# Attention stacks dealt over all 128 partitions, with q zero in the other head's lanes

## The chip, the core and the metric

The kernel runs on one core of a Trainium2 chip. The core has a matrix engine (TensorE, PE in the rows; its weight loads are PEld), a vector engine (DVE), a scalar engine (ACT), GpSimd (POOL), a queue of its own for DMA issues (SyncE, SP) and 16 DMA engines. The metric is the device time of one execution in microseconds; lower is better.

## The reference

A gated cross-attention block followed by a mixture of experts, all in float32. x and ctx have shape (8, 128, 256): eight batches, 128 channels, 256 positions. Cut to what matters here:

```python
q, k, v = Wq @ layernorm(x) + bq, Wk @ ctx + bk, Wv @ ctx + bv      # per batch: (128, 256)
q, k, v = (a.reshape(8, 16, 8, 256) for a in (q, k, v))            # 16 heads of 8 channels
dot = einsum('bhdt,bhds->bhts', q, k) / sqrt(8)
mask = target_mask * source_mask
dot = mask * dot - (1 - mask) * 1e6
out = einsum('bhts,bhds->bhdt', softmax(dot) * mask, v)
x = x + tanh(g_xattn) * out
# then a router picks 6 of 64 experts for each token, each expert is silu(t W1) W2,
# a shared expert is added, and x = x + tanh(g_ffn) * (routed + shared)
```

## The kernel before

**Accuracy and stacks.** The head products need float32 accuracy from the faster fp32r products. So q and k, already masked, are split into a "high" part that fp32r holds exactly and a "low" rest, and one product is made over a stack of rows: for q the rows are high, low, high, low (8 channels each) and for k high, low, low, high, 32 rows in all, then four mask rows, then, in q, two rows with the negative row maximum. A first product over 36 rows (`AROWS`) gives the scores whose maximum DVE takes; a second over 38 rows (`BROWS`), with q and k exchanged and the maximum inside, gives the transposed scores that ACT turns into exponentials. Each batch has a stack `q_st` and a stack `k_st` of 128 partitions x 8 x 256: the even heads on partitions 0 to 37, the odd heads on partitions 64 to 101. There are three buffers of each, so batch b uses buffer b mod 3.

**How a stack is made.** Eight projections (`project`, line 1067; j even is k, j odd is q, two batches each) go through DVE (`full`, line 801), ACT (`high`, line 665) and DVE or POOL (`low`, line 553 and 806). `send_parts(j)` writes high and low to DRAM (line 369: six DMAs for k, four for q). `load_stacks(b)` reads them back into the stack with 12 DMAs: four of q (line 395) and four of k (line 396) of 16 rows each, two mask rows for q (line 399) and two for k (line 401). `send_max(b)` writes the row of maxima, high and low, into the q stack with four DMAs (line 409). All of these stand in SP's program in one order written out by hand: mask rows, sends 0 and 1, stacks 0 and 1, sends 2 and 3, stack 2, the shared expert's weights, sends 4 to 7, then for each batch its maxima and, from batch 1 on, the stack two batches ahead, which first waits until the second products of the batch that used the buffer are done (line 385).

**The pipeline.** A loop over steps a issues work on PE, DVE and ACT; step a takes head a mod 16 of batch a // 16, so a batch is 16 steps. At each step PE makes the first product of one head (line 1152, two matmuls of 256 columns into one of three PSUM banks) and DVE reduces it (line 907). From step 24 on, every second step has a second product for a pair of heads (line 1170, four matmuls of 256 columns), ACT's exponential (line 711), and every fourth step the product with v for four heads (line 1186; 32 columns of weights each, eight matmuls, two records each). In between come transposes, the attention output, the second layer norm, the router, and POOL's `ranks` (line 345) and `dispatch` (six indirect DMAs, line 570). The remaining projections hang at steps 2, 6, 10 and 14 (`fulls_at`). ACT zeroes the 16 blocks of `slots` by DMA at the steps of `blanks_at` (line 684); `place` of batch 0, at step 70, waits for them all.

**After it.** Routing of the last batches, the shared expert, 66 expert tiles whose weights SP loads in a ring of eight (line 433), and a weighted sum over six experts, part of it on PE with an identity (line 1320).

Of the kernel before, what the change touches and what calls it, by code (L numbers as in the profile page):

```python
# [5 lines left out]
def build_gated_block(nc, x, ctx_in, mask, g_xattn, g_ffn, wq, bq, wk, bk, wv, bv, gate, w_a, w_b, sgu, sd, out):  # L6
# [8 lines left out]
    P = 128  # L15
    B, T = x.shape[1], x.shape[2]
    H, D = 16, 8
# [16 lines left out]
    MROW = 4 * D  # L34
    AROWS = MROW + 4
    BROWS = AROWS + 2
# [6 lines left out]
    with es:  # L43
# [9 lines left out]
        mask_rows = nc.dram_tensor("mask_rows", [B, 10, T], F32).ap()  # L53
# [23 lines left out]
        mask_hl = sb("mask_hl", [B, 10, T], F32R)  # L77
# [54 lines left out]
        s_h = sb("s_h", [P, SC, NT])  # L132
        s_th = sb("s_th", [P, 2, 512])
        with ExitStack() as late:
            y6 = late.enter_context(nc.sbuf_tensor("y6", [P, B, K, T], F32))
        with ExitStack() as attention:
            q_st, k_st = [None] * 3, [None] * 3
            for n in (2, 0, 1):
                for name, st in (("q_st", q_st), ("k_st", k_st)):
                    st[n] = attention.enter_context(nc.sbuf_tensor(f"{name}{n}", [P, HP, T], F32R))  # L140
# [16 lines left out]
        def ps(name, banks):  # L157
# [9 lines left out]
        ld_w, ld_wv, ld_small, ld_mask, ld_gate, ld_shared = [sem(n) for n in (  # L167
            "ld_w", "ld_wv", "ld_small", "ld_mask", "ld_gate", "ld_shared")]
        ld_x, ld_ctx, ld_bc = [[sem(f"{n}{i}") for i in range(2)] for n in ("ld_x", "ld_ctx", "ld_bc")]
        ident_done, v_proj, lows_p = sem("ident_done"), sem("v_proj"), sem("lows_p")  # L170
        consts = sem("consts")
        dv = sem("dv")
# [87 lines left out]
        MAX_IN = 16 * 4  # L260
# [20 lines left out]
        blanks_at = {LAG + 4 + 2 * n: n for n in range(E // 4)}  # L281
# [72 lines left out]

        @block.sync
        def _(sp):
# [5 lines left out]
            def send_parts(j):  # L362
                parts, n = (q_parts if j % 2 else k_parts), j // 2

                def send(t, at):
                    for half in range(2):
                        dst = parts[2 * n:2 * n + 2, half, at, :, :].rearrange("b p t -> p b t")
                        src = t[half * HALF:half * HALF + HALF, j % RB, :].bitcast(F32)
                        sp.dma_start(dst, src.rearrange("p (b t) -> p b t", b=2)).then_inc(parts_out[j], 16)  # L369

                sp.wait_ge(highs, j + 1)
                send(high, 0)
                if j % 2 == 0:
                    send(high, 2)
                sp.wait_ge(*low_done(j))
                send(low, 1)

            def load_stacks(b):
                s, use = b % 3, stack_in[b % 3]
                if b == 0:  # L380
                    sp.wait_ge(aug_out, 16)
                sp.wait_ge(parts_out[b // 2 * 2], PARTS_OUT[0])
                sp.wait_ge(parts_out[b // 2 * 2 + 1], PARTS_OUT[1])
                if b >= 3:
                    sp.wait_ge(b_done, 8 * (b - 2))
                flatq = q_st[s][:, :, :].bitcast(F32).rearrange("p h t -> p (h t)")
                flatk = k_st[s][:, :, :].bitcast(F32).rearrange("p h t -> p (h t)")
                masks = mask_rows[b].rearrange("r (o t) -> r o t", o=1)
                for half in range(2):
                    at = half * HALF  # L390
                    qp = q_parts[b, half].rearrange("l (d h) t -> (l d) (h t)", h=HP)
                    kp = k_parts[b, half].rearrange("l (d h) t -> (l d) (h t)", h=HP)
                    for u in range(2):
                        row = at + 2 * D * u
                        sp.dma_start(flatq[row:row + 2 * D, :], qp).then_inc(use, 16)  # L395
                        sp.dma_start(flatk[row:row + 2 * D, :], kp[D * u:D * u + 2 * D, :]).then_inc(use, 16)  # L396
                for half in range(2):
                    at = half * HALF + MROW
                    sp.dma_start(q_st[s][at:at + 4, :, :].bitcast(F32),
                                 masks[0:4].to_broadcast([4, HP, T])).then_inc(use, 16)  # L400
                    sp.dma_start(k_st[s][at:at + 6, :, :].bitcast(F32),
                                 masks[4:10].to_broadcast([6, HP, T])).then_inc(use, 16)

            def send_max(b):
                sp.wait_ge(nm_done, 2 * (b + 1))
                for half in range(2):
                    for hl in range(2):
                        row = half * HALF + AROWS + hl
                        sp.dma_start(q_st[b % 3][row:row + 1, :, :].bitcast(F32),
                                     nm[half * HP:half * HP + HP, b % 2, hl, :].bitcast(F32)).then_inc(max_in, 16)  # L410

            sp.wait_ge(aug, 5)
            sp.dma_start(mask_rows, mask_hl[:, :, :].bitcast(F32)).then_inc(aug_out, 16)
            send_parts(0)
            send_parts(1)
            load_stacks(0)
            load_stacks(1)
            send_parts(2)
            send_parts(3)
# [3 lines left out]
            for j in range(FULLS, B):  # L423
                send_parts(j)
# [37 lines left out]
            sp.wait_ge(b_done, NP - 16)  # L462
            for e in range(4):
                load_weights(Ex(0, e))
            sp.wait_ge(b_done, NP)
            for e in range(4, WR):
# [898 lines left out]
```

## Time and profile before

| | |
|---|---|
| median of 3 runs | 476.97 us (476.54 to 487.14) |
| the profiled execution | 476.83 us; 475.1 us from first to last instruction (the span) |
| busy share of the span | PE 80%, DVE 49%, POOL 39%, ACT 36% |
| mean granted clock of TensorE | 0.776 |
| chain that ended last, by engine | PE 50%, DMA 21%, SP's queue 13%, DVE 7% |
| DMA | 83.55 MB, 176 GB/s over the span |

The profile counts an engine as busy while one of its instructions runs; register, semaphore and DMA-issuing instructions are not counted. The granted clock is a share of 2.4 GHz: 1.00 is that, 0.50 is 1.2 GHz. The chain of waits is followed back from the last instruction: at each point to what released it, or to the instruction before it on its engine; SPq is SP's queue of DMA issues. The table by stretch gives for a stretch of time the busy time of each engine with its count of instructions, the clock and what the DMA engines did. Matmul records end by a model, so a busy PE need not be PE at its peak.

### The profile page before, as it was taken

To read this page: it belongs to the slowest core of one execution; us is meant where nothing else is said; L and a number is where in the kernel's file an instruction comes from. 1 tells how busy PE (TensorE), PEld (TensorE's weight loads), DVE (VectorE), ACT (ScalarE), POOL (GpSimd) and SP (SyncE) were. 2 spreads that over 40 slices of the span, in tenths; PEclk is the share of its full clock that TensorE was granted. 3 is DMA by queue.
4 is the path that set the end of the run, shared out by engine and by line. 5 is a ranking of instruction groups with operands and counts; after the bars stand their busy time and mean duration, and the time that the engine had idled before them with its cause. 6 is when DMAs were issued, how large, how long until landed. Compare 5 with 4: busy or idle time off the path is not lost.

```text
span 475.1 us, 8286 instructions
## 1 busy us (share of the span) xinstructions
PE 380.2 (80%) x2339; PEld 267.6 (56%) x2339; DVE 233.6 (49%) x660; ACT 171.2 (36%) x348; POOL 183.1 (39%) x250
## 2 busy tenths in 40 slices
PE   1427912998869999999989487799999999999526
PEld 0114602665546666656544343699888887888425
DVE  3715921645746565656435356344444443444256
ACT  1110101543534343534446001155454554554243
POOL 4141300000606464555648863145444444444400
PEclk9865955555855555555799969999999999999959
DMA  7698595796908191821055123189999999998096
GB/s 251 161 131 157 94 175 194 249 239 217 223 20 139 37 134 42 125 51 48 28 173 170 51 81 106 34 240 278 276 297 290 293 279 275 287 287 252 31 380 239
DMA packets 48685, 83.55 MB, mean 176 GB/s; under 512 B 8983, under 2 KB 36096, under 8 KB 47624
## 3 DMA queue, kind: packets, MB, share of 16 engines
q1 hardware_dynamic: 33008, 58.41, 51.1%
q0 software_dynamic: 5568, 13.16, 8.9%
q10 hardware_dynamic: 10080, 11.62, 8.0%
q8 instruction: 15, 0.25, 0.2%
q14 instruction: 14, 0.11, 0.1%
HBM read 54.59 MB, written 30.67 MB: 179 GB/s over the span
## 4 chain that ended last, share of the span: by engine, by line
PE 50%; DMA 21%; SPq 13%; DVE 7%; issue 4%; POOL 2%; ACT 1%; DVEq 1%; ACTq 0%; POOLq 0%
PE b L1186 9%; DMA rows<-slots 8%; PE b L1152 8%; PE score L1278 8%; SPq L369 5%; PE score L1170 4%; DMA k_st<-mask_rows 4%; PE score L1287 4%; PE b L1287 4%; DMA q_parts<-low 3%; DMA y<-routed 3%; PE b L1268 3%; PE b L1113 2%; SPq L395 2%; SPq L396 2%
## 5 line engine op out<-in xcount | busy, mean ns | idle before, releaser
L907 DVE TENSOR_REDUCE mx<-b 128x2 f32<-128x512 f32 x128 | 82.6, 685 | 74.7 <-PE b L1152 74.1
L711 ACT ACTIVATE probs<-score 128x1024 f32<-128x1024 f32 x64 | 64.7, 1025 | 98.1 <-PE score L1170 97.9
L603 POOL DMA_INDIRECT routed<-y_sb,s_idx x66 | 64.2, 972 | 84.2 <-ACT y_sb L736 63.9
L1152 PE MATMUL b<-k_st,q_st 36*128 36x256 f32 x256 | 70.3, 453 | 20.0 <-DMA k_st<-mask_rows 19.8
L1152 PEld LDWEIGHTS b<-k_st,q_st 36*128 36x128 f32 x256 | 49.9, 294 | 50.4 <-issue 30.8
L1170 PE MATMUL score<-q_st,k_st 38*128 38x256 f32 x256 | 56.6, 410 | 19.3 <-DMA q_st<-nm 19.3
L1278 PE MATMUL score<-xe,w_sb 128*88 128x128 f32 x528 | 68.7, 273 | 1.2 <-ACT xe L723 1.2
L1278 PEld LDWEIGHTS score<-xe,w_sb 128*88 128x88 f32 x528 | 63.7, 156 | 7.3 <-issue 1.6
L1016 DVE SCALAR_TENSOR_TENSOR hs<-th,score 88x256 f32<-88x256 f32 x66 | 27.5, 417 | 69.8 <-ACT th L730 67.2
L570 POOL DMA_INDIRECT slots<-xn,slot_u x48 | 47.9, 998 | 30.0 <-DVE slot_u L869 15.6
L1170 PEld LDWEIGHTS score<-q_st,k_st 38*128 38x128 f32 x256 | 43.9, 289 | 22.6 <-DMA q_st<-nm 19.6
L1186 PE MATMUL b<-probs,v_pad 128*32 128x256 f32 x512 | 54.1, 564 | 0.0
L730 ACT ACTIVATE th<-score 88x256 f32<-88x256 f32 x66 | 25.1, 380 | 31.2 <-PE score L1278 31.1
L1287 PE MATMUL score<-w_sb,hs 88*128 88x256 f32 x132 | 34.6, 384 | 0.9 <-DVE hs L1016 0.2
L1287 PE MATMUL b<-w_sb,hs 88*128 88x256 f32 x132 | 34.1, 380 | 0.1
L723 ACT ACTIVATE xe<-b 128x256 f32<-128x256 f32 x66 | 24.9, 378 | 16.4 <-PE b L1268 15.3
L1268 PE MATMUL b<-ident,rows 128*128 128x128 f32 x132 | 26.8, 285 | 3.4 <-DMA rows<-slots 2.3
L1186 PEld LDWEIGHTS b<-probs,v_pad 128*32 128x32 f32 x512 | 17.4, 144 | 18.5 <-issue 15.7
L559 POOL TENSOR_SCALAR v_pad<-vals,mask_c 128x128 f32<-128x128 f32 x16 | 9.6, 613 | 47.3 <-PE b L1186 47.2
L587 POOL TENSOR_TENSOR rstd<-var,neg_half 128x1 f32<-128x1 f32 x8 | 4.6, 573 | 52.4 <-DVE var L914 52.4
L1287 PEld LDWEIGHTS score<-w_sb,hs 88*128 88x128 f32 x132 | 22.4, 190 | 4.2 <-issue 1.8
L1287 PEld LDWEIGHTS b<-w_sb,hs 88*128 88x128 f32 x132 | 22.4, 190 | 2.2 <-DVE hs L1016 0.5
(160 smaller groups left out, 445.9 us busy)
## 6 DMA issues: line engine op xcount, KB each, us to landing
w_sb<-in_w_a SPq DMA_DIRECT2D x66, 324.0 KB
rows<-slots SPq DMA_DIRECT2D x66, 134.0 KB, 6.5
slots<-prod ACTq DMA_DIRECT2D x16, 536.0 KB, 4.7
y<-routed SPq DMA_DIRECT2D x8, 768.0 KB, 9.3
q_st<-q_parts SPq DMA_DIRECT2D x32, 128.0 KB
k_st<-k_parts SPq DMA_DIRECT2D x32, 128.0 KB
w_sb<-in_w_b SPq DMA_DIRECT2D x66, 44.0 KB
k_parts<-high SPq DMA_DIRECT2D x16, 128.0 KB, 7.2
```

The costliest lines, as they stand in the source:

```text
L570: pool.indirect_dma_start(out=slots, out_offset=bass.IndirectOffsetOnAxis(ap=slot_u[:, b, k:k + 1], axis=0), in_=xn[:, b, :], in_offset=No ...
L603: pool.indirect_dma_start(out=routed, out_offset=bass.IndirectOffsetOnAxis(ap=s_idx[:, e.r:e.r + 1], axis=0), in_=y_sb[:, e.r % 4, :], in_ ...
L711: act.activation(probs[:, p % 4, 0:1024], score[p % 2][:, :], ACT.Exp, scale=1.0 / ROOT).then_inc(exp_done, 1)
L730: act.activation(th[:, e.r % 2, :], bank[3 + e.r % 2][0:IC, 0:2 * P], ACT.Tanh, scale=0.5).then_inc(th_done, 1)
L907: dve.tensor_reduce(mx[:, b % 2, :, h % 2 * HP + h // 2], bank[a_bank[a]].rearrange("p (c s) -> p c s", c=TC), AX.X, ALU.max).then_inc(max ...
L1016: dve.scalar_tensor_tensor(hs[:, e.r % 2, :, :].rearrange("p c n -> p (c n)"), th[:, e.r % 2, :], 1.0, bank[3 + e.r % 2][0:IC, 0:2 * P], A ...
L1152: last = mm(bank[a_bank[a]][:, c * T:(c + 1) * T], q_st[b % 3][at:at + AROWS, h // 2, c * P:(c + 1) * P], k_st[b % 3][at:at + AROWS, h // ...
L1170: last = mm(score[p % 2][:, o:o + T], k_st[b % 3][at:at + BROWS, h // 2, c * P:(c + 1) * P], q_st[b % 3][at:at + BROWS, h // 2, :], start= ...
L1186: last = mm(bank[6][32 * i:32 * i + 32, 0:T], v_pad[:, b % 2, c, 4 * g + i, :], pr[:, i % 2, c, :], start=(c == 0), stop=(c == TC - 1))
L1268: last = tr(bank[7 * (e.r % 2)][:, k * P:(k + 1) * P], rows[:, e.r % 4, k * P:(k + 1) * P], ident[:, :])
L1278: last = mm(bank[3 + e.r % 2][0:IC, c * P:(c + 1) * P], w1_sb[:, e.r % WR, k, c * IC:(c + 1) * IC], xe[:, e.r % 2, k, :], start=(k == 0), ...
L1287: last = mm(bank[5 + e.r % 2][:, 0:T], hs[:, e.r % 2, c, :], w2_sb[0:IC, e.r % WR, c, :], start=(c == 0), stop=(c == 1))
```

## The change

1. A stack's rows are dealt over all 128 partitions. Row r of a group of 16 goes to partition 8 r + lane; lanes 0 and 1 hold the even heads' rows, 2 and 3 the odd heads', lane 4 the mask rows, and two rows at the end the maxima. k of both heads stands side by side in one column range, so `k_st` keeps 8 x 256 columns; `q_st` gets 16 x 256, a range for each head, and is zero in the lanes of the other head. The unused lanes of k are 1.0.
2. The first product runs over 126 rows, the second over 128. The second takes both heads of a pair in one moving operand: two matmuls of 512 columns instead of four of 256. The row of maxima is two DMAs instead of four.
3. The zeros and ones are written once for each of the three buffers: DVE `q_st0`, ACT `q_st1`, POOL `q_st2` and the three `k_st`. The mask rows go to DRAM in two steps, the second repeating each row eight times.
4. In the head of the program, ACT's queue sends q of j = 1 and loads the q part of stacks 0 and 1; several of its first loads come later, `mask_b` first. The wait for `mask_r` leaves DVE.
5. `blanks_at` runs from step 6 every four steps instead of from 28 every two. The first eight experts' weights are asked for when batch 6's second products are done, instead of four at batch 5's and four at the end. Some SBUF tensors change places.

```diff
-    MROW = 4 * D
-    AROWS = MROW + 4
-    BROWS = AROWS + 2
+    LANES = 8
+    MASK_LANE = 4
+    AROWS = P - 2
...
-        blanks_at = {LAG + 4 + 2 * n: n for n in range(E // 4)}
+        blanks_at = {6 + 4 * n: n for n in range(E // 4)}
...
+        def q_lane(s, lane, u, lo=0, hi=2 * D):
+            heads = q_st[s][:, :, :].bitcast(F32).rearrange("p h t -> p (h t)")
+            return heads[LANES * lo + lane:LANES * hi:LANES, u * HP * T:(u + 1) * HP * T]
+
+        def k_lane(s, lane, lo=0, hi=2 * D):
+            return k_st[s][:, :, :].bitcast(F32).rearrange("p h t -> p (h t)")[LANES * lo + lane:LANES * hi:LANES, :]
...
+        def load_q(eng, b):
+            eng.wait_ge(parts_out[b // 2 * 2 + 1], PARTS_OUT[1])
+            for u in range(2):
+                qp = q_parts[b, u].rearrange("l (d h) t -> (l d) (h t)", h=HP)
+                for n in range(2):
+                    eng.dma_start(q_lane(b % 3, 2 * u + n, u), qp).then_inc(stack_in[b % 3], 16)
...
+            def load_masks(b):
+                s, use = b % 3, stack_in[b % 3]
+                if b < 3:
+                    sp.wait_ge(zeroed[b], 2)
+                sp.wait_ge(aug_out, 32)
...
+                for u in range(2):
+                    sp.dma_start(q_lane(s, MASK_LANE, u, 4 * u, 4 * u + 4), rows_q).then_inc(use, 16)
+                    sp.dma_start(k_lane(s, MASK_LANE, 4 * u, 4 * u + 4), rows_k).then_inc(use, 16)
...
             def load_stacks(b):
...
+                load_masks(b)
+                load_k(b)
+                load_q(sp, b)
...
+            for j in range(2):
+                higher(j)
+            send_parts(act, 1)
+            act.dma_start(mask_bc[:, 2 * T:B * T], flat_mask[:, 2 * T:B * T].to_broadcast([P, (B - 2) * T])).then_inc(ld_bc[1], 16)
+            act.dma_start(w_sb[:, 2, :], wv).then_inc(ld_wv, 16)
+            act.dma_start(bv_sb[:, :], bv.to_broadcast([P, P])).then_inc(ld_wv, 16)
+            for b in range(2):
+                act.wait_ge(zeroed[b], 2)
+                load_q(act, b)
...
                     for c in range(TC):
-                        last = mm(bank[a_bank[a]][:, c * T:(c + 1) * T], q_st[b % 3][at:at + AROWS, h // 2, c * P:(c + 1) * P],
-                                  k_st[b % 3][at:at + AROWS, h // 2, :], start=True, stop=True)
+                        last = mm(bank[a_bank[a]][:, c * T:(c + 1) * T],
+                                  q_st[b % 3][0:AROWS, h % 2 * HP + h // 2, c * P:(c + 1) * P],
+                                  k_st[b % 3][0:AROWS, h // 2, :], start=True, stop=True)
...
+                    heads = q_st[b % 3][:, :, :].rearrange("p (u h) t -> p u h t", u=2)
                     for c in range(TC):
-                        for i in range(2):
-                            o, at = (i * TC + c) * T, i * HALF
-                            last = mm(score[p % 2][:, o:o + T], k_st[b % 3][at:at + BROWS, h // 2, c * P:(c + 1) * P],
-                                      q_st[b % 3][at:at + BROWS, h // 2, :], start=True, stop=True)
+                        last = mm(score[p % 2][:, c * 2 * T:(c + 1) * 2 * T].rearrange("p (u t) -> p u t", u=2),
+                                  k_st[b % 3][:, h // 2, c * P:(c + 1) * P], heads[:, :, h // 2, :], start=True, stop=True)
```

PE in the pipeline, first batch's second products, before (the name left of the arrow is the PSUM bank; size is of the output, and x2 or x4 the number of matmuls):

```order
L1152 MATMUL b7<-k_st1,q_st1 128x256 x2
L1152 MATMUL b0<-k_st1,q_st1 128x256 x2
L1170 MATMUL score1<-q_st0,k_st0 128x256 x4
L1152 MATMUL b1<-k_st1,q_st1 128x256 x2
L1152 MATMUL b7<-k_st1,q_st1 128x256 x2
L1170 MATMUL score0<-q_st0,k_st0 128x256 x4
```

The same place of the changed program:

```order
L1183 MATMUL b7<-k_st1,q_st1 128x256 x2
L1183 MATMUL b0<-k_st1,q_st1 128x256 x2
L1201 MATMUL score1<-q_st0,k_st0 128x512 x2
L1183 MATMUL b1<-k_st1,q_st1 128x256 x2
L1183 MATMUL b7<-k_st1,q_st1 128x256 x2
L1201 MATMUL score0<-q_st0,k_st0 128x512 x2
```

The order is the same; the second product of a pair has half as many matmuls of twice the columns.

SP's queue in the head, before, from the mask rows to the first rows of stack 0:

```order
L413 DMA mask_rows<-mask_hl 8x2560
L369 DMA k_parts<-high 64x2x256 x4
L369 DMA k_parts<-low 64x2x256 x2
L369 DMA q_parts<-high 64x2x256 x2
L369 DMA q_parts<-low 64x2x256 x2
L395 DMA q_st0<-q_parts 16x2048
L396 DMA k_st0<-k_parts 16x2048
```

The changed program, from the mask rows to the first mask loads of stack 0:

```order
L428 DMA mask_small<-mask_hl 8x2048
L430 DMA mask_rows<-mask_small 512x1x256
L373 DMA k_parts<-high 64x2x256 x4
L373 DMA k_parts<-low 64x2x256 x2
L404 DMA q_st0<-mask_rows 4x2048
L405 DMA k_st0<-mask_rows 4x2048
```

These two rows come four times, twice for each of the first two stacks, and behind them the queue goes on:

```order
L412 DMA k_st0<-k_parts 16x2048 x4
L412 DMA k_st1<-k_parts 16x2048 x4
L373 DMA k_parts<-high 64x2x256 x4
L373 DMA k_parts<-low 64x2x256 x2
L373 DMA q_parts<-high 64x2x256 x2
L373 DMA q_parts<-low 64x2x256 x2
```

The mask loads of both stacks now stand ahead of the rows of k, and the q rows are gone from this queue. They are on ACT's, between its first two "high" and its next two:

```order
L685 ACTIVATE high<-full 128x512 x2
L373 DMA q_parts<-high 64x2x256 x2
L373 DMA q_parts<-low 64x2x256 x2
L690 DMA mask_bc<-in_mask 128x1536
L691 DMA w_sb<-in_wv 128x128
L692 DMA bv_sb<-in_bv 128x128
L387 DMA q_st0<-q_parts 16x2048 x4
L387 DMA q_st1<-q_parts 16x2048 x4
L696 DMA g_sb<-in_g_xattn 128x1
L697 DMA g_sb<-in_g_ffn 128x1
L698 DMA gate_sb<-in_gate 128x128
L685 ACTIVATE high<-full 128x512 x2
```

Before, ACT's queue held the first loads alone and then four "high" one after the other.

## Rows read from the trace of the kernel before

**Rows 1.** The page's slices of 11.9 us: TensorE's granted clock, in tenths.

```profile
PEclk9865955555855555555799969999999999999959
```

**Rows 2.** Table by stage: stretch, length, busy us of each engine, clock, DMA share, GB/s.

```profile
core 0: us, PE busy (x) PEld busy (x) DVE busy (x) ACT busy (x) POOL busy (x), PEclk, DMA share, GB/s
...
38.90:60.80 21.90, 20.77 (x84) 13.11 (x84) 19.28 (x32) 2.89 (x5) 5.07 (x4) 0.73 0.69 125
60.80:80.20 19.40, 0.11 (x3) 0.04 (x2) 1.01 (x2) 0.00 (x0) 0.00 (x0) 0.50 0.90 214
...
171.55:195.90 24.35, 24.07 (x151) 14.88 (x153) 14.75 (x32) 10.20 (x14) 13.25 (x21) 0.50 0.52 86
...
231.50:262.10 30.60, 28.04 (x226) 14.14 (x225) 12.18 (x33) 16.71 (x25) 18.70 (x28) 1.00 0.46 139
```

**Rows 3.** Chain of waits, head of the program: start us, us, what.

```profile
2.84 5.81 DMA mask_r<-in_mask
...
19.68 0.62 SPq L369
...
20.34 2.37 DMA q_parts<-low
...
23.64 0.42 SPq L395
...
40.42 12.56 DMA q_parts<-low
...
78.19 1.93 DMA q_st<-nm
```

**Rows 4.** Table by stretch, as rows 2: four stretches with one kind of work.

```profile
57.50:60.50 3.00, 3.00 (x12) 2.54 (x12) 3.00 (x6) 0.00 (x0) 0.00 (x0) 0.50 1.10 120
...
310.00:440.00 130.00, 126.39 (x858) 111.14 (x856) 57.04 (x245) 66.26 (x184) 59.57 (x62) 1.00 1.01 278
460.00:463.00 3.00, 3.00 (x8) 2.37 (x9) 2.17 (x6) 2.07 (x6) 0.00 (x0) 0.50 1.02 424
464.00:470.00 6.00, 6.00 (x29) 5.09 (x29) 5.03 (x11) 3.15 (x8) 0.00 (x0) 1.00 0.87 330
```

**Rows 5.** Groups of instructions, PE, from 460 to 470 us: busy us, mean ns.

```profile
L1320 PE MATMUL b<-y,ident 128*128 128x256 f32 x35 | 10.1, 447 | 13.5 <-ACT y L765 13.5
```

**Rows 6.** Table by stretch for line 907 alone: DVE's reduces, clock, DMA.

```profile
80.20:231.50 151.30, 66.81 (x103) 0.53 0.55 122
122.69:128.94 6.25, 3.84 (x6) 1.00 1.08 232
...
171.55:181.82 10.27, 3.87 (x6) 0.50 0.76 129
```

**Rows 7.** Chain of waits in the pipeline.

```profile
84.58 1.86 PE b L1186 x16
86.44 0.73 PE b L1152 x4
87.17 0.43 PE score L1170 x4
...
93.73 0.21 PE b L1152
...
249.50 1.00 PE b L1186 x16
```

**Rows 8.** Instructions in order of time, POOL: start us, us, engine, line, what.

```profile
7.88 1.81 POOL L534 MEMSET v_pad<- 128x2048 f32 x1
...
173.64 0.97 POOL L570 DMA_INDIRECT slots<-xn,slot_u  x1 [0.30 <-issue]
...
288.97 0.97 POOL L570 DMA_INDIRECT slots<-xn,slot_u  x1 [0.30 <-issue]
```

**Rows 9.** Table by stretch, as rows 2: the first stack loads.

```profile
24.00:38.00 14.00, 2.16 (x9) 1.62 (x7) 1.77 (x4) 1.35 (x3) 4.84 (x6) 0.62 1.05 121
```

**Rows 10.** Chain of waits at the fourth batch's stack.

```profile
94.48 0.35 SPq L395
...
101.21 9.23 DMA k_st<-mask_rows
...
110.49 0.58 PE b L1152
```

More of the change, by code:

```diff
@@ L138, in build_gated_block @@
             for n in (2, 0, 1):
-                for name, st in (("q_st", q_st), ("k_st", k_st)):
-                    st[n] = attention.enter_context(nc.sbuf_tensor(f"{name}{n}", [P, HP, T], F32R))
+                for name, st, heads in (("q_st", q_st, H), ("k_st", k_st, HP)):
+                    st[n] = attention.enter_context(nc.sbuf_tensor(f"{name}{n}", [P, heads, T], F32R))
+        s_h = sb("s_h", [P, SC, NT])
+        s_th = sb("s_th", [P, 2, 512])
         w_sb2 = sb("w_sb2", [P, WR, W1 + 2 * T])
@@ L171, in build_gated_block @@
         consts = sem("consts")
+        zeroed = [sem(f"zeroed{n}") for n in range(3)]
+        zero_col = sem("zero_col")
         dv = sem("dv")
@@ L353, in build_gated_block, with send_parts, send @@
         flat_mask = mask.rearrange("(o b) t -> o (b t)", o=1)
+        def q_lane(s, lane, u, lo=0, hi=2 * D):
[3 more added lines that the diff above has]
+            return k_st[s][:, :, :].bitcast(F32).rearrange("p h t -> p (h t)")[LANES * lo + lane:LANES * hi:LANES, :]
+        def send_parts(eng, j):
+            parts, n = (q_parts if j % 2 else k_parts), j // 2
+            def send(t, at):
+                for half in range(2):
+                    dst = parts[2 * n:2 * n + 2, half, at, :, :].rearrange("b p t -> p b t")
+                    src = t[half * HALF:half * HALF + HALF, j % RB, :].bitcast(F32)
+                    eng.dma_start(dst, src.rearrange("p (b t) -> p b t", b=2)).then_inc(parts_out[j], 16)
+            eng.wait_ge(highs, j + 1)
+            send(high, 0)
+            if j % 2 == 0:
+                send(high, 2)
+            eng.wait_ge(*low_done(j))
+            send(low, 1)
+        def load_q(eng, b):
[4 more added lines that the diff above has]
+                    eng.dma_start(q_lane(b % 3, 2 * u + n, u), qp).then_inc(stack_in[b % 3], 16)
         @block.sync
@@ L360, in _ @@
             sp.dma_start(w_sb[:, 1, :], wq).then_inc(ld_w, 16)
[L362 to L376, printed above, removed]
@@ L387, in load_stacks @@
[L387 to L396, printed above, removed]
@@ L405, in send_max @@
                 sp.wait_ge(nm_done, 2 * (b + 1))
[L406 to L419, printed above, removed]
+                for hl in range(2):
+                    sp.dma_start(q_st[b % 3][AROWS + hl:AROWS + hl + 1, :, :].bitcast(F32),
+                                 nm[:, b % 2, hl, :].bitcast(F32)).then_inc(max_in, 16)
+            sp.wait_ge(aug, 4)
+            sp.dma_start(mask_small, mask_hl[:, :, :].bitcast(F32)).then_inc(aug_out, 16)
@@ L523, in _ @@
             pool.sem_inc(ident_done, 1)
+            for s in range(2):
+                pool.memset(k_st[s][:, :, :].bitcast(F32), 1.0).then_inc(zeroed[s], 1)
             deviation(0, 0, 2)
@@ L647, in _ @@
         def _(act):
+            act.dma_start(mask_b[:, :], mask).then_inc(ld_mask, 16)
             act.dma_start(b_sb[:, 0:1], bk).then_inc(ld_small, 16)
@@ L665, in higher @@
                 act.activation(high[:, j % RB, :], full[:, j % RB, :], ACT.Copy).then_inc(highs, 1)
-            for j in range(FULLS):
+            for j in range(2):
[7 more added lines that the diff above has]
+                load_q(act, b)
+            act.dma_start(g_sb[:, 0:1], g_xattn.to_broadcast([P, 1])).then_inc(ld_wv, 16)
+            act.dma_start(g_sb[:, 1:2], g_ffn.to_broadcast([P, 1])).then_inc(ld_wv, 16)
+            act.dma_start(gate_sb[:, :, :], gate).then_inc(ld_gate, 16)
+            for j in range(2, FULLS):
                 higher(j)
```

84 lines of the change are left out of this document (43 added, 41 removed).

## The prediction

> **What bounds the kernel now.** I read the page's slices first, then a table by stage. The slices [rows 1] show the clock that TensorE was granted: half speed in most of the first half of the span, full speed in most of the second. The table [rows 2] gives the stages: from 38.9 us the first 24 heads in 21.9 us, then 19.4 us in which PE does 0.11 us of work while the DMA engines are 0.90 busy, then the attention pipeline to 231.5, where PE is 24.07 of every 24.35 us busy at clock 0.50. From 231.5 on the clock is 1.00 or near it, and the change hardly touches that part.
>
> So two things count. In the head it is SP's list of DMA issues: the chain of waits goes through SP nearly all the way from 19.7 to 78.2 us [rows 3], with one wait of 12.56 us for a landing, and the second product (into score) starts only when the rows of maxima, last in that list, are in. In the pipeline it is PE at half clock: a batch is 16 steps, and for one batch DVE works 14.75, POOL 13.25 and ACT 10.20 of the 24.35 us [rows 2].
>
> **Why the clock is low.** With 36-row products alone PE is busy 3.00 of 3.00 us at clock 0.50 [rows 4]. The pipeline, 99% busy, is at 0.50 too [rows 2]. The experts, whose products have 88 and 128 rows, run at 1.00 with PE 97% busy [rows 4]. So time busy does not raise the clock; rows in use seem to. Zeros in the operands do not seem to hold it down: the last sums multiply by the identity, 128 rows with one entry per column that is not zero, and in them the clock rose from 0.50 to 1.00 [rows 4, 5]. The changed products use 126 and 128 rows, with half or more of q being zeros. I take it that the clock goes to 1.00 in the pipeline.
>
> **The pipeline, summed.** A stretch of six steps that happened to get the full clock took 6.25 us; the same six of a later batch took 10.27 [rows 6]. 24.35 x 6.25 / 10.27 gives 14.8 us a batch for the old products at full clock. The new ones cost more. In the chain a single product of 256 columns adds 0.21 us at half clock, but four of the second kind add 0.43 [rows 7]: two heads stream at a time, one on the upper rows and one on the lower. Full rows end that. Two heads then cost 4 x 0.21 = 0.85 for the first product and as much for the second (two products of 512 columns): 1.71, and with 0.15 of filling 1.86 us, against 0.73 + 0.43 = 1.16 now [rows 7]. At full clock I take 0.85 + 0.15 = 1.0. PE's other work in a batch is 24.07 - 8 x 1.16 = 14.8 us; the value products went from 1.86 to 1.00 when the clock rose [rows 7], a factor of 0.54, which leaves 8.0. With eight pairs that is 8 x 1.0 + 8.0 = 16.0 us of PE a batch. POOL's round is 13.25 of work [rows 2] and six gaps of 0.30 between its dispatches [rows 8], 15.1; DVE's work is 14.75. Engines this close wait for one another, so I take 16.5 us a batch, between 15.6 and 19. The 103 steps that are left once the second product runs [rows 6] then take 106, and I add 4 for the clock's rise and for late stacks: 110 instead of 151.3.
>
> The Trainium skill (TensorE: Matmul & The Clock Gate, Part 3) advises the opposite of this edit: products over few rows should sit in distinct row groups and run concurrently, since few rows take as long as all. The trace agrees that they overlap [rows 7]; by that rule alone the edit only loses, and gives the time of the first rival below.
>
> **The head, summed.** From the mask rows to the first batch's maxima SP issues 83 DMAs now: 1 + 10 + 24 + 10 + 12 + 2 + 20 + 4. After the change it is 2 + 6 + 16 + 10 + 12 + 2 + 20 + 2 = 70; 4 sends and 8 loads of q go to ACT's queue. A send takes 0.62 us there and a stack load 0.42 [rows 3]; I take 0.35 for a mask load. Going through it: mask rows are ready by about 10 (mask_r, which landed after 5.81 us [rows 3], is no longer waited for), the first k sends are out by 16, eight mask loads by 19, eight k loads by 23. ACT meanwhile sends q, issues three loads and the eight q loads, and is free for the next "high" at about 25.5, so SP's ten sends of j = 2 and 3 run from 26 to 33. Twelve loads of stack 2, with a landing of 2.4 as at the first such wait [rows 3], end at 40; then 2 loads, 20 sends of 0.65 (54) and two rows of maxima (55.5) that land in 1.9 [rows 3]: 57.5. I add 2.5 for full queues and take 60 instead of 80.2; with the old landing wait of 12.56 it would be 70. PE is not late: its first heads come at about 28, and 24 of them take 22 us [rows 2].
>
> Landings get faster, since a stack load now reaches 16 partitions eight apart instead of 16 neighbours. With little but stack loads in flight the DMA engines were 1.05 busy at 121 GB/s [rows 9]; the experts' loads over all partitions gave 278 at 1.01 [rows 4]. Two stacks (2.4 MB) then take some 9 us, not the 16 of now.
>
> **Edits taken at nothing.** The memsets: POOL's 1.81 us for 2048 elements [rows 8] makes 3.6 for the first two k stacks and 5.4 for the third pair, ahead of rstd values; DVE's and ACT's 4096 elements cost 3.6 at that rate, and 5.1 at the 0.64 that DVE took for 512 in a reduce [rows 6]. They lie beside the first loads, of which the last that matters landed at 8.65 [rows 3]; without that cover 2 to 5 us would show, and 1 of them is in the 10 above. The second mask DMA (0.5 MB) lies beside the k sends. The zeroing of slots, 16 x 536 KB, spreads over steps 6 to 66 instead of 28 to 58; it is issued up to four steps before place needs it, so 0 to 3 us can show, inside the 4. The first expert weights come while 40 us of routing are still ahead of their use.
>
> **The tail.** After the last head, twelve pairs of second products at full clock cost about 0.2 us more each: 2 us.
>
> **Sum.** The last head ends at 60 + 110 = 170 instead of 231.5: -61.5 + 2 = -59.5. The profiled execution took 476.8 us (span 475.1 and 1.7 around it), 0.1 below the median of 476.97, so 476.8 - 59.5 = 417.3. With 57.5 and 15.6 a batch it is 405; with 17.2 and 8 of stalls, 426. POOL sets a floor: its eight rounds start at about step 52 (88 us) and need 8 x 15.1 = 121 and up to 1 each of waiting, so dispatch ends at 209 to 217 at best, against 290 now [rows 8], which is 396 to 404.
>
> **Rivals.**
> *The clock stays at half; slower.* Each pair of heads then costs 1.86 instead of 1.16, 5.6 a batch: 24.35 + 5.6 = 29.9. 103 steps take 193 and end at 253: 476.8 + 21.5 + 2 = 500. It turns slower where a batch takes over 26.3 us, (229.5 - 60) / 103 x 16. For it: no row here shows this kind of product with all rows in use. Against it: [rows 4, 5]. Chance 0.08. The Trainium skill (TensorE: Matmul & The Clock Gate, Part 1) says that the gate follows how busy PE has been; by that a PE that is 99% busy has its full clock already, and more rows change nothing. This trace disagrees: 0.50 at 99% [rows 2].
> *The stacks come late.* A stack may load only when the second products of three batches back are done, ten steps ahead of its use: 10.3 us at the new pace. At batch 3 it took from 94.5 to 110.4, 16 us, with zeroing in the same queues [rows 10]. Each stack that is still that slow stalls 5.7 us; two to four do: 429 to 440. For it: zeroing now lies beside more loads; against it: the spread rows [rows 4, 9]. Chance 0.14.
> *The head does not shrink.* Five zeroings, 2.7 MB, now fall into the stretch in which the DMA engines were 0.90 busy [rows 2]. The second product then starts at 74, and the time is 431. Chance 0.10.
>
> **Chances.** The forecast, 405 to 426 us around 417, has 0.64; the three rivals hold 0.32, and 0.04 is for faster still. The range 402 to 446 takes in the forecast's bounds and the second and third rival and leaves out the first. About 2% (9.5 us) is what a measurement of this kernel can tell from no change: faster than 467 is 0.92, within it 0.02, slower 0.06, the last two both from the first rival.
>
> **What would show it.** Clock near 1.00 from about 65 to 170 us; 103 reduces at about 1.03 us a step; four first products in about 0.5 us; value products at 1.00; the first second product near 60; waits for a stack under 3 us each. Clock 0.50 with PE full would refute the main step; full clock with steps of 1.3 us would mean POOL, DVE or the stacks; a start after 70, the DMA queues.

## The result: 432.98 us, in the upper part of the range

The changed kernel takes 432.98 us (median of 4 runs, 428.97 to 433.94), beside 477.45 us for the kernel before on the same chip: a ratio of 0.9058, 95% interval 0.8983 to 0.9134. The forecast was 417.3 with a range of 402 to 446. The time lies outside the 405 to 426 to which the prediction gave 0.64, and inside the range only because that took in the prices of the second and third rival (429 to 440 and 431). The kernel is faster for the reason given, the clock, but the gain is 44.5 us and not 59.5, and the clock alone did not bring it, as the experiments show. The profiled execution took 432.2 us (span 430.5).

The page's slices of 10.8 us of the changed kernel, TensorE's granted clock and the DMA engines' share, which answer to [rows 1]:

```profile
PEclk9855976988989999999986899999999999999759
DMA  7698994564633515018312222999999999996296
```

The long stretch of 5s is gone. From the second product's start in the seventh slice to the last head in the eighteenth, what is left below 9 is the 6 of the seventh slice, the 8s of the ninth and tenth and the 8 of the twelfth, which the experiments take up. The table by stage of the changed kernel, with the columns of [rows 2]:

```profile
41.70:61.50 19.80, 16.25 (x81) 11.12 (x80) 19.80 (x35) 2.90 (x5) 7.47 (x8) 0.93 1.00 314
61.50:69.40 7.90, 0.01 (x1) 0.02 (x1) 0.04 (x1) 0.00 (x0) 0.00 (x0) 0.50 0.70 192
69.40:135.18 65.78, 57.57 (x427) 37.39 (x427) 43.14 (x87) 34.95 (x47) 16.96 (x25) 0.89 0.52 159
...
152.49:169.79 17.30, 16.50 (x135) 10.22 (x133) 14.05 (x32) 10.27 (x15) 13.25 (x21) 1.00 0.38 118
```

The first line holds the first 24 heads, the second the time in which PE waits for the second product to start (7.9 us, 19.4 before), the third the first 55 of the 103 steps that then follow (a batch is 16 steps), the last one an undisturbed batch: 17.3 us at clock 1.00 instead of 24.35 at 0.50. DVE's reduces in the pipeline (length, busy us and count, clock, DMA share, GB/s), the answer to the first of [rows 6]:

```profile
69.40:187.20 117.80, 66.83 (x103) 0.94 0.43 132
```

So of the time that went, 10.8 us lie ahead of the second product's start (69.4 instead of 80.2) and 33.5 in the 103 steps (117.8 instead of 151.3). Behind the last head the two kernels agree: 430.5 - 187.2 = 243.3, and 475.1 - 231.5 = 243.6 before.

SP's issues in the head of the changed kernel, in order of time (start us, us, queue, line, what, count): L373 is a send of parts, L404 and L405 load mask rows, L412 and L387 k and q of a stack, L424 sends the rows of maxima.

```profile
30.07 2.59 SPq L373 DMA_DIRECT2D k_parts<-high  x4
...
35.32 1.27 SPq L373 DMA_DIRECT2D q_parts<-low  x2
36.69 0.63 SPq L404 DMA_DIRECT2D q_st<-mask_rows  x1
...
40.44 2.42 SPq L412 DMA_DIRECT2D k_st<-k_parts  x4
42.90 2.49 SPq L387 DMA_DIRECT2D q_st<-q_parts  x4
...
47.07 3.24 SPq L373 DMA_DIRECT2D k_parts<-high  x4
...
58.07 4.13 SPq L373 DMA_DIRECT2D k_parts<-high  x4
...
64.86 1.63 SPq L373 DMA_DIRECT2D q_parts<-low  x2
66.54 1.22 SPq L424 DMA_DIRECT2D q_st<-nm  x2
```

The chain of waits goes through this list up to the rows of maxima, and shows further on what a stall looks like (start us, us, what):

```profile
28.92 1.16 ACT high L685 x2
30.08 0.63 SPq L373
...
67.18 2.17 DMA q_st<-nm
69.39 1.22 PE score L1201 x2
```

```profile
90.55 4.12 DMA q_st<-q_parts
...
94.71 0.79 PE b L1183 x2
95.50 0.85 PE score L1201 x2
```

From 90.55 on the fourth batch's stack is what PE waits for, and its next products (0.85 us for two of 512 columns, 0.47 at full clock, at 153.73 below) run at half clock.

### The profile page after: what moved, and what is told of

Read it like the earlier page. It is cut to its first block, busy times and chain, and to the rows that moved or that the text cites. A ratio compares the mean times of both kernels' runs of the same rounds, so it can differ in the third digit from the quotient of the medians.

```text
span 430.5 us, 8023 instructions
## 1 busy us (share of the span) xinstructions
PE 341.4 (79%) x2211; PEld 245.3 (57%) x2211; DVE 232.3 (54%) x659; ACT 175.3 (41%) x349; POOL 193.3 (45%) x255
## 4 chain that ended last, share of the span: by engine, by line
PE 43%; DMA 21%; DVE 13%; SPq 12%; issue 4%; POOL 2%; ACTq 2%; ACT 1%; DVEq 1%; POOLq 0%
DMA rows<-slots 9%; PE score L1309 8%; PE b L1217 5%; SPq L373 5%; PE b L1183 5%; DVE mx L939 5%; PE score L1201 5%; PE score L1318 4%; PE b L1318 4%; DMA y<-routed 3%; PE b L1299 3%; PE b L1145 3%; SPq L412 2%; DMA routed<-y_sb,s_idx 2%; SPq L387 2%
## 5 line engine op out<-in xcount | busy, mean ns | idle before, releaser
L1183 PE MATMUL b<-k_st,q_st 126*128 126x256 f32 x256 | 60.6, 337 | 10.9 <-DMA q_st<-q_parts 7.1
L1183 PEld LDWEIGHTS b<-k_st,q_st 126*128 126x128 f32 x256 | 41.6, 202 | 32.4 <-DVE mx L939 18.3
L1201 PE MATMUL score<-q_st,k_st 128*128 128x512 f32 x128 | 43.8, 427 | 8.8 <-DMA q_st<-nm 8.8
L1217 PE MATMUL b<-probs,v_pad 128*32 128x256 f32 x512 | 36.0, 401 | 0.0
L1201 PEld LDWEIGHTS score<-q_st,k_st 128*128 128x128 f32 x128 | 21.1, 201 | 10.3 <-DMA q_st<-nm 9.1
L1217 PEld LDWEIGHTS b<-probs,v_pad 128*32 128x32 f32 x512 | 13.7, 112 | 18.1 <-issue 10.1
L349 POOL TENSOR_SCALAR mask_bc<-iota_e,xn 128x64 f32<-128x64 f32 x42 | 20.3, 507 | 0.7
```

The lines of the kernel that those rows point to most:

```text
L1183: last = mm(bank[a_bank[a]][:, c * T:(c + 1) * T], q_st[b % 3][0:AROWS, h % 2 * HP + h // 2, c * P:(c + 1) * P], k_st[b % 3][0:AROWS, h // ...
L1201: last = mm(score[p % 2][:, c * 2 * T:(c + 1) * 2 * T].rearrange("p (u t) -> p u t", u=2), k_st[b % 3][:, h // 2, c * P:(c + 1) * P], head ...
L1217: last = mm(bank[6][32 * i:32 * i + 32, 0:T], v_pad[:, b % 2, c, 4 * g + i, :], pr[:, i % 2, c, :], start=(c == 0), stop=(c == TC - 1))
```

## Experiments

Twelve runs in four groups; kernels of one group ran on one chip and share its runs of the kernel before. The first group holds the changed kernel itself, as a measure.

> The changed kernel itself once more, as the measure for the three runs beside it. Every theory: 429 to 434 us; second product's first row at 69.4 us of the span, first of the per-head products at 40.6.

It took 430.38 us, a ratio of 0.8995 (0.894 to 0.905); second product at 68.0, first of the per-head products at 39.1 (the reduce).

### Rows without the rest, and the rest without rows

The old layout, queues and order, with zeros in the unused rows; the second product is changed in the same way, and the six buffers are zeroed once, ahead of their first loads:

```diff
-                        last = mm(bank[a_bank[a]][:, c * T:(c + 1) * T], q_st[b % 3][at:at + AROWS, h // 2, c * P:(c + 1) * P],
-                                  k_st[b % 3][at:at + AROWS, h // 2, :], start=True, stop=True)
+                        last = mm(bank[a_bank[a]][:, c * T:(c + 1) * T], q_st[b % 3][0:P, h // 2, c * P:(c + 1) * P],
+                                  k_st[b % 3][0:P, h // 2, :], start=True, stop=True)
```

> The kernel before, with its stacks, its queues and its sends, but both products read all 128 partitions of the stacks (the unused ones hold zeros, written once). Both heads of a pair are summed in each product, so the scores are other numbers; the instructions keep their count and the columns they stream. My theory (the rows in use give TensorE its clock): granted clock 0.9 to 1.0 between the second product's start and the last head instead of 0.50, that start at about 80 as before, and a time of 435 to 447. Rival (the clock hangs on something else, as the order of the work): clock 0.50 there, a time of 477 or more; 500 if the pairs of heads no longer overlap.

Measured: 474.19 us, a ratio of 0.9744 (0.9661 to 0.9827). The clock rose, the time hardly fell. Three batches by stage:

```profile
139.17:162.15 22.98, 18.87 (x149) 13.46 (x149) 14.25 (x31) 10.26 (x14) 11.94 (x17) 0.87 0.55 90
162.15:184.21 22.06, 17.79 (x150) 13.15 (x150) 14.26 (x32) 10.25 (x14) 13.62 (x22) 0.89 0.57 96
184.21:207.39 23.18, 18.64 (x151) 13.51 (x151) 14.25 (x31) 10.25 (x14) 13.52 (x21) 0.87 0.55 90
```

PE's busy time falls from 24.07 to some 18.4 a batch, but a batch takes 22.7 us: PE now stands still. The chain of waits says for what (L398 and L399 are stack loads):

```profile
146.67 0.33 SPq L398
...
149.81 0.42 SPq L399
...
151.33 9.95 DMA k_st<-mask_rows
161.32 0.80 PE b L1160 x2
```

All twelve loads are issued in 5 us, and the last lands 9.95 us later. The DMA queues of a stretch of those loads (packets, MB, time as a share of 16 engines), first here from 147 to 156 us, then in the changed kernel from 127 to 137:

```profile
q1 hardware_dynamic: 291, 1.09, 92.9%
```

```profile
q1 hardware_dynamic: 256, 1.02, 34.6%
```

16 engines x 9 us x 0.929 are 134 engine-us for 1.09 MB of a stack that lies on 16 neighbouring partitions a load, against 16 x 10 x 0.346 = 55 for 1.02 MB of one dealt over every eighth partition: some 2.3 times the engine time for about the same bytes. The first figure has some packets of mask rows in it, the second none; the packets of 8 KB in these two windows, in both kernels rows of q and k read from the same layout in DRAM, took 0.97 us each on the mean (128 of them) and 0.43 (125). So my expectation of 435 to 447 failed: rows give the clock, as I said, but at that pace the old stacks arrive late in every batch, and behind the waits the clock falls again (0.87). In the pipeline that is 151.3 us before, 141.9 with rows alone, 117.8 in the changed kernel. The 103 reduces with rows alone:

```profile
84.51:226.40 141.89, 67.39 (x103) 0.87 0.58 129
```

From this kernel to the changed one more differs than the loads (the width of the second product, the order on the queues, the zeroing). The loads are what PE waits for (16.4 us in the four batches from 115.64 to 207.39), and the zeroing was tried by itself further down; the other two were not.

The other way round, the changed kernel with products over a quarter of the rows:

```diff
-   q_st[b % 3][0:AROWS, h % 2 * HP + h // 2, c * P:(c + 1) * P], k_st[b % 3][0:AROWS, h // 2, :]
+   q_st[b % 3][0:32, h % 2 * HP + h // 2, c * P:(c + 1) * P], k_st[b % 3][0:32, h // 2, :]
...
-   k_st[b % 3][:, h // 2, c * P:(c + 1) * P], heads[:, :, h // 2, :]
+   k_st[b % 3][0:32, h // 2, c * P:(c + 1) * P], heads[0:32, :, h // 2, :]
```

> The changed kernel, but both products read partitions 0 to 31 only, which leaves out three quarters of the contraction, the maxima among them. Loads, sends and order are as in the changed kernel. My theory: the granted clock goes back to 0.50 in the row of products; a batch goes from 17.3 to 28 to 31 us, and the time to 485 to 505, which prices what the kernel would cost had the zeros not counted. Rival (the width of the second product or the order gives the clock): clock 1.00, 17.3 us a batch, 430 to 435.

Measured: 500.49 us, a ratio of 1.0293 (1.0235 to 1.035), beside the 500 that the prediction gave to the rival of the half clock. That the two agree so well is in part luck: the second product starts at 72.3 and not 60, and the 103 steps take 178.4 us (72.3 to 250.7) and not 193. A batch by stage, and the chain in it:

```profile
178.16:207.10 28.94, 28.94 (x134) 17.14 (x133) 14.95 (x33) 10.30 (x14) 13.23 (x20) 1.00 0.22 72
```

```profile
208.42 1.15 PE b L1183 x4
209.57 0.85 PE score L1201 x2
210.43 1.86 PE b L1217 x16
```

PE is busy without a gap, and the sixteen value products take 1.86 us, what they take at 0.50 in [rows 7]; with all rows in use they take 1.00:

```profile
153.73 0.47 PE score L1201 x2
154.20 1.00 PE b L1217 x16
```

The 1.00 in the clock column needs a word. This trace holds no record of the clock before 261.8 us, where a rise is noted, and the column prints full speed where there is none. I ran the kernel once more for such records:

> The products over partitions 0 to 31 once more, which leaves out three quarters of the contraction, for a profile with records of the granted clock in the row of products, which the first one lacks before 261 us. My theory: 0.50 there, 28.9 us a batch, about 500 us. Rival: 1.00, so that something other than the clock doubles the durations.

It took 505.97 us, and again the first record is a rise, at 258.7 us, behind the last head. So the half clock of this kernel is read from durations of an unchanged instruction and from a first record that is a rise, not from a record of 0.50.

The two kernels together show that rows in use, zeros among them, make the difference. They do not show that few rows rule the full clock out: the kernel before had it from 122.69 to 128.94 us [rows 6], while its products over 36 and 38 rows ran, and no run says what let it rise there.

### Why the head is 9 us longer than forecast

First the wait that the changed kernel's list of waits shows for PE before its first heads (us, times, longest):

```profile
PE b L1106 <- DMA g_sb<-in_g_ffn: 16.2, 1, 16.2
```

The loads of g had moved behind the eight q loads on ACT's queue. Putting them ahead again:

```diff
             act.dma_start(bv_sb[:, :], bv.to_broadcast([P, P])).then_inc(ld_wv, 16)
+            act.dma_start(g_sb[:, 0:1], g_xattn.to_broadcast([P, 1])).then_inc(ld_wv, 16)
+            act.dma_start(g_sb[:, 1:2], g_ffn.to_broadcast([P, 1])).then_inc(ld_wv, 16)
             for b in range(2):
                 act.wait_ge(zeroed[b], 2)
                 load_q(act, b)
-            act.dma_start(g_sb[:, 0:1], g_xattn.to_broadcast([P, 1])).then_inc(ld_wv, 16)
-            act.dma_start(g_sb[:, 1:2], g_ffn.to_broadcast([P, 1])).then_inc(ld_wv, 16)
```

> Only the three small loads of the gates g_xattn, g_ffn and the router's gate move, from behind the eight q loads on ACT's queue to ahead of them. In the profile of the changed kernel the loads of g start at 27.24 and land at about 38.9, and TensorE stands 16.2 us for them before the first per-head product at 40.6. My theory (SP's list and its sends set when the second product starts, not the first product): the first per-head product comes at 32 to 34 us, the second product still starts at 68 to 70, the time is that of the changed kernel within 2 us. Rival (the late first product is what delays the whole row): the second product starts at 61 to 63 and the time falls by 6 to 8 us.

433.1 us, a ratio of 0.8988 (0.8907 to 0.9069): no change, as expected, with the second product at 69.1. But the first heads did not come at 32 to 34. The chain shows another wait in place of the one removed:

```profile
26.90 10.32 DMA k_st<-k_parts
37.36 1.62 PE b L1183 x6
```

The stacks of the first two batches land 10 us after their last issue in this kernel, whatever PE does before, and the first reduce comes at 38.2. Now the other end, the rows of maxima behind SP's 20 sends:

```diff
             def send_max(b):
                 sp.wait_ge(nm_done, 2 * (b + 1))
-                for hl in range(2):
+                for hl in range(2 if b else 0):
...
+                        if b == 0:
+                            act.wait_ge(nm_done, 2)
+                            for hl in range(2):
+                                act.dma_start(q_st[0][AROWS + hl:AROWS + hl + 1, :, :].bitcast(F32),
+                                              nm[:, 0, hl, :].bitcast(F32)).then_inc(max_in, 16)
```

> Only the two sends of batch 0's negative maxima move from SP's queue, where they stand behind 20 sends of parts that end at 66.5 us, to ACT's queue. In the changed kernel nm of batch 0 is ready at about 58. My theory (the place on SP's list is what holds the second product): it starts at 60 to 62 instead of 69.4 and the time falls by 7 to 9 us, to about 425. Rival (the DMA engines, 1.00 busy from 41.7 to 61.5, would hold the maxima on any queue, or the second batch's stacks are late instead): the second product starts earlier by under 3 us, or a new stall appears behind it, and the time falls by under 3 us.

425.68 us, a ratio of 0.8888 (0.8828 to 0.8947), 4.7 us below the changed kernel beside it (the two intervals just touch), where I had expected 7 to 9. The second product starts at 62.8, against 68.0 in the profile of that group's changed kernel:

```profile
55.54 0.60 ACTq L730
56.18 6.55 DMA q_st<-nm
62.77 1.22 PE score L1206 x2
```

So SP's list was the holder, as expected; but among transfers that keep the DMA engines full (1.09 busy from 56.18 to 62.73) the rows land after 6.55 us and not 2.17, which gives back 4.4 of the 11 us that the earlier issue won (56.18 instead of 67.18). Both moves together:

> Both moves at once: the gates' loads ahead of the q loads, and batch 0's maxima on ACT's queue. My theory: the first product starts at 32 to 34, the second at 52 to 55, and the time is 417 to 420, 14 us or so below the changed kernel: each move hides what the other leaves. Rival (full DMA queues in the head give back what is won): the second product starts early, but the stacks of the third and fourth batch come as late as before, and the time is no better than with the maxima's move alone.

425.33 us, a ratio of 0.8905 (0.8843 to 0.8967), the same as the maxima's move alone. My expectation of 417 to 420 failed: the first heads still wait for the stacks' landing (11.04 us), and the second product starts at 61.7.

```profile
26.42 11.04 DMA k_st<-k_parts
...
55.41 6.28 DMA q_st<-nm
61.74 1.22 PE score L1206 x2
```

The zeroing of the slots is part of what fills those queues. With its old steps:

```diff
-        blanks_at = {6 + 4 * n: n for n in range(E // 4)}
+        blanks_at = {LAG + 4 + 2 * n: n for n in range(E // 4)}
```

> Only the zeroing of the slots goes back to the steps of the kernel before (every second step from step 28 on, instead of every fourth from step 6). My theory: in the head the DMA engines are less full (1.00 at 314 GB/s now), SP's 20 sends end 3 to 5 us earlier and the second product starts at 64 to 67 instead of 69.4; behind it the zeroing collides with the stacks of the fourth and fifth batch, whose stalls (4.6 us and 2.7 us idle of VectorE) grow by as much. The time is within 3 us of the changed kernel. Rival: the stalls are due to the zeroing's present place and go away, 6 to 10 us faster; or the denser zeroing costs 5 us or more.

431.93 us, a ratio of 0.8935 (0.889 to 0.8979), an interval that overlaps that of the changed kernel in the first group (0.894 to 0.905); the time is within 2 us of that run's. The second product starts at 65.7, against 69.4 and 68.0 in the changed kernel's two profiles, and PE's waits for the stacks of the fourth and fifth batch grow from 7.1 (6.1 in the second profile) to 10.4 us. First this kernel, then the changed one:

```profile
PE b L1183 <- DMA q_st<-q_parts: 10.4, 2, 8.4
```

```profile
PE b L1183 <- DMA q_st<-q_parts: 7.1, 2, 4.3
```

### Why the 103 steps take 117.8 us

An undisturbed batch takes 17.3 us with PE busy 16.5 and DVE 14.05. In this kernel DVE reduces half of the keys:

```diff
-   bank[a_bank[a]].rearrange("p (c s) -> p c s", c=TC),
+   bank[a_bank[a]].rearrange("p (c s) -> p c s", c=TC)[:, :, 0:P],
```

> The changed kernel, but each maximum is taken over half of the keys (128x2x128 of 128x2x256), so that the row of reduces on VectorE takes about 0.4 us each instead of 0.69; the maxima are those of half the keys. In the undisturbed batches TensorE is busy 16.5 us of 17.3 and VectorE 14.05. My theory (the two hand work to and fro, and TensorE is close to its bound): VectorE's busy time falls by 4 to 5 us a batch, the batch only from 17.3 to 16.5, and the time by 3 to 6 us. Rival (VectorE's turn sets the pitch): a batch falls to 14.5 or less and the time by 12 us or more.

426.59 us, a ratio of 0.8835 (0.8801 to 0.887), 5.3 us below the kernel with the old zeroing in the same group. Two batches by stage, and a wait that the changed kernel does not have there:

```profile
132.79:149.04 16.25, 15.14 (x133) 10.17 (x132) 10.38 (x32) 10.08 (x14) 12.82 (x20) 1.00 0.38 120
149.04:166.10 17.06, 15.15 (x134) 10.20 (x133) 10.38 (x32) 10.08 (x14) 14.00 (x23) 1.00 0.42 128
```

```profile
PE b L1183 <- DMA q_st<-q_parts: 2.2, 2, 1.5
```

DVE's work falls by 3.7 us a batch and the batch by 0.2 to 1.1: PE and DVE hand work to and fro. PE's busy time falls too, from 16.5 to 15.15, though its products are the same; so part of the 16.5 is no work of its own, and how much PE needs by itself is not shown. When DVE is fast the stacks are the next to be late; they are never far off. So the last kernels load the stacks over two queues: with the maxima's move, and the q loads of a stack behind the last exponential of the batch that frees it.

```diff
             def load_stacks(b):
...
                 load_k(b)
-                load_q(sp, b)
+                if b < 3:
+                    load_q(sp, b)
...
                     act.activation(probs[:, p % 4, 0:1024], score[p % 2][:, :], ACT.Exp, scale=1.0 / ROOT).then_inc(exp_done, 1)
+                    if p % 8 == 7 and p // 8 + 3 < B:
+                        load_q(act, p // 8 + 3)
```

> The changed kernel with batch 0's maxima on ACT's queue and, from the fourth batch on, the four q loads of a stack issued on ACT's queue behind the batch's last exponential, so that SP issues 8 loads of a stack and ACT 4 at the same time. In the changed kernel the 12 loads of the fourth batch take 10 us from the first to the last issue, and VectorE stands 4.9 and 5.5 us for its stack and 3.7 us for the fifth batch's. My theory (issue on one queue is most of that): each stall falls by 2 to 3 us and the time by 4 to 7 us against the maxima's move alone, to 419 to 422. Rival (the DMA engines, which carry the zeroing between these loads, set the landing): the stalls stay and the time stays at 424 to 427.

421.06 us beside 480.41 for the kernel before (medians; a ratio of 0.876, for which there is no interval). Beside the kernel with the maxima's move alone, which ran on another chip, that is 4.6 us, as expected; in the two profiles the 103 steps take 110 us and 116.3, and PE's waits for stacks there are 2.8 and 7.0. Those of this kernel, between 62 and 130 us:

```profile
PE b L1191 <- DMA k_st<-k_parts: 2.8, 2, 1.6
```

and from 67.5 us, 5.2 behind the second product's start, the clock does not fall until the last head is done. The slices of the page, and the 103 reduces as above:

```profile
PEclk9999977999999999999779999999999999999759
```

```profile
63.00:173.00 110.00, 66.91 (x103) 0.98 0.47 147
```

With the stacks nearly in time the row of steps takes 110 us. That is the number of the forecast, but by chance: a batch still takes 17.3 us and not 16.5, which over 103 steps makes 111.4 already, and nothing is added to it, where the forecast had 106 and 4.

```profile
120.64:137.94 17.30, 16.46 (x134) 10.19 (x132) 14.05 (x32) 9.95 (x15) 13.55 (x22) 1.00 0.41 126
```

Once more for the spread:

> The kernel with batch 0's maxima and the q loads from the fourth batch on on ACT's queue, once more, for an interval against the kernel before. My theory: 417 to 424 us, a ratio of 0.87 to 0.885, granted clock 1.00 without a break from the second product's start to the last head. Rival (the first run fell well by chance): 425 us or more, with the clock's falls behind the fourth and fifth batch's stacks back.

419.51 us beside 481.56, a ratio of 0.871 of the medians. The clock without a break, which I had expected, did not come: in this profile PE waits 2.5 us once for a stack, and the slices of the clock (10.5 us each) have an 8 at 84 to 95 us. The 103 steps take 110.5 us all the same. Single runs of the two lie between 406 and 427, so that I claim no more than about 10 us below the changed kernel. Last, the same with the zeroing packed into steps in which no stack is loaded:

> The same, and the 16 zeroings of the slots leave the steps in which stacks are loaded (steps 25 to 38, 50 to 53, 65 and 66 instead of every fourth from 6). My theory: what the two queues leave of the stalls at the fourth and fifth batch goes, the head's DMA engines are freer, the clock does not fall behind the stalls, and the time is 412 to 418. Rival (zeroing is not what the stacks wait for): no change against the two queues alone.

421.78 us, a ratio of 0.8745 (0.8655 to 0.8836): no better, and my expectation of 412 to 418 failed. The stalls behind are gone, but ten zeroings packed behind the second product's start now lie beside the second batch's maxima, which land after 8.87 us:

```profile
PE score L1210 <- DMA q_st<-nm: 5.5, 1, 5.5
```

## The prediction, step by step

- **The clock** was right, in mechanism and in size. The pipeline ran at 1.00 where it was undisturbed, with half of q and more being zeros; with a quarter of the rows PE was busy 28.94 of 28.94 us, its durations were those of half speed, and the time came to the 500 of the first rival, in part by luck. The Trainium skill (TensorE: Matmul & The Clock Gate, Part 1) lets the clock follow how busy PE has been. This kernel with few rows goes against that, as the kernel before did.
- **The batch** was forecast at 16.5 us, PE at 16.0 of it; it was 17.3 and 16.5. Over 103 steps that is 111.4 instead of 106. DVE and PE alternate at each step, and a batch is 0.8 us longer than PE's busy time, where I had allowed 0.5. The other 0.5 us, PE's 16.5 for 16.0, need not be work: see the half reduces.
- **Late stacks**: 4 us allowed, 117.8 - 111.4 = 6.4 measured, two waits of PE of 7.1 us together and a fall of the clock behind each. That is the second rival, with two stacks late as it said, but at 3 to 4 us of PE's time each and not 5.7. The split into batch and stacks is an estimate: the changed kernel's second profile has 115.5 us of steps, the kernel with two queues 110. With two queues the waits fall to 2.8 us; moving the zeroing brought nothing by itself, nor on top of the two queues.
- **The head** is the step that failed most: 69.4 us and not 60. The path was the forecast one, through SP's list, and its terms were too small. ACT's "high" for j = 2 and 3 came at 28.9 and not 25.5, so SP's ten sends ended at 36.6 and not 33 (+3.6). There was no slack on the other side: SP's own loads of k, forecast to end at 23, ended at 30.0, since a mask load took 0.56 to 0.70 us to issue (once 1.13) where I took 0.35, a k load 0.62 where I took 0.42, and the first sends were out at 18.4 and not 16. The twelve loads of stack 2 took 2.6 and 5.0 us to issue where I took 4.6 (+3.0); their landing wait was longer than forecast (7.06 and not 2.4), but the mask loads hid all but 1.3 of it (-1.1). That is, but for rounding, the 5.4 by which stack 2 is late, 45.4 and not 40. The 20 sends took 19.4 us (47.1 to 66.5) and not 13, with the DMA engines 1.03 busy at 319 GB/s: I had priced an issue at 0.65 us from a stretch with room in the queues. With the two loads ahead of them that is 21.1 and not 14 (+7.1). The maxima took 2.9 and not 3.5 (-0.6). Together +11.9, of which my 2.5 for full queues cover a part: +9.4.
- **PE is not late** in the head was right in effect, wrong in number: the first heads came at 40.6 and not 28. In the changed kernel it cost nothing, because SP's list was later still.
- **The memsets** cost nothing, as forecast: ACT's 4096 elements lay beside its own first loads.
- **The tail**: +2 us forecast, -0.3 measured.
- **Sum**: 417.3 + 9.4 (head) + 7.8 (steps) - 2.3 (tail) = 432.2, the profiled execution's time.

The prediction spoke of the faster landings in the head and in the second rival alone. The gain in the pipeline needs both sides of the change: rows with the old loads leave 141.9 of the 151.3 us, the new layout with products over 32 rows takes 178.4, and both together 117.8.

Which part of the changed loads counts most in the 2.3 times, the packets show in part: it is the rows of q and k, at 0.97 against 0.43 us a packet, and not the mask rows alone. But the sixteen packets of the first load took 0.31 to 0.46 us with the old layout too; only behind them, with several loads in flight, most took 1.0 to 1.2. The old loads are also issued closer together, 0.46 us from one to the next and not 0.6 to 0.8. How much of the difference is due to where the rows land and how much to that pace was not taken apart.

## What to carry to other kernels

When an edit speeds up the engine that bounds a stage, take the loads of that stage and ask whether each still lands within the shorter stage: here the clock with the old loads gave 2.6%, the whole change 9.4%. Issue times and landings read in a stretch with room in the queues are no price for a stretch in which the DMA engines are full; there the bytes over the rate may be the better sum, which was not tried here. And a wait that is cut on one queue is worth only as much as the next one in line leaves: g's loads gave nothing, and of the maxima's 11 us earlier issue 6.6 were left.

## What was not expected of the hardware

- Rows of 8 KB that loads of 16 brought to 16 neighbouring partitions took 0.97 us of a DMA engine each on the mean, to every eighth partition 0.43; for a stack's megabyte, with some mask rows in the first, it was 134 against 55 engine-us. The first load of a burst was no slower than the spread ones.
- Issuing the load to every eighth partition took 0.6 us of the queue's time and more, the one to neighbours 0.42.
- Behind a wait of PE of some 4 us the products ran at half clock for a while: 0.85 us instead of 0.47 for the second product's two matmuls at 95.50. A late transfer so costs more than its wait.
